# A two-branch graph layer: the first residual load waits for the last feature remainder, and gaps move the layers' weights and operands

**Trace summary.** How to read it: one execution, slowest core, us unless ns; L and a number is a source line. 1 busy time by engine, 2 the same in 40 slices (tenths; PEclk the granted TensorE clock), 3 DMA queues, 4 the chain that set the end, 5 groups by cost and what they waited for, 6 DMA issues and landing times.

```text
span 407.5 us, 4833 instructions
## 1 busy us (share of the span) xinstructions
PE 401.8 (99%) x1757; PEld 326.6 (80%) x1757; DVE 219.6 (54%) x267; ACT 220.4 (54%) x258; POOL 8.4 (2%) x19
## 2 busy tenths in 40 slices
PE   7999999999999999999999999999999999999997
PEld 2688888888888888888888888888888888888886
DVE  3899887655455335552645517445273444755223
ACT  4977768648474623555434555334564335766034
POOL 0000000000000000000100001000000000000100
PEclk9999999999999999999999999999999999999999
DMA  8998884643645174335473335653265541740100
GB/s 268 420 407 333 310 328 179 241 173 136 220 187 167 66 257 174 121 126 201 168 295 141 127 144 203 260 202 121 88 257 207 206 191 40 269 170 2 51 0 27
DMA packets 14030, 76.22 MB, mean 187 GB/s; under 512 B 1920, under 2 KB 2176, under 8 KB 6080
## 3 DMA queue, kind: packets, MB, share of 16 engines
q1 hardware_dynamic: 12240, 71.18, 46.3%
q0 software_dynamic: 1200, 3.93, 3.0%
q10 hardware_dynamic: 576, 0.92, 0.7%
HBM read 73.93 MB, written 2.10 MB: 187 GB/s over the span
## 4 chain that ended last, share of the span: by engine, by line
PE 96%; DMA 2%; DVE 1%; SPq 1%; issue 0%; DVEq 0%
PE acc L576 24%; PE acc L579 24%; PE acc L575 24%; PE second_acc L579 3%; PE second_acc L575 3%; PE second_acc L576 3%; PE hidden L576 3%; PE hidden L575 3%; PE hidden L579 3%; PE second_acc L593 2%; DMA x_rows<-x_tiles 2%; PE acc L593 2%; PE merged L576 1%; PE merged L575 1%; PE merged L579 1%; PE hidden L734 0%
## 5 line engine op out<-in xcount | busy, mean ns | idle before, releaser
L575 PE MATMUL acc<-adj_hi,feat_lo 128*128 128x512 f32 x432 | 168.6, 390 | 0.0
L576 PE MATMUL acc<-adj_hi,feat_hi 128*128 128x512 f32 x432 | 168.5, 390 | 0.0
L579 PE MATMUL acc<-adj_lo,feat_hi 128*128 128x512 f32 x432 | 168.5, 390 | 0.0
L412 DVE TENSOR_TENSOR adj_lo<-adj_raw,adj_hi 128x2048 fp32r<-128x2048 f32 x48 | 108.3, 2288 | 37.9 <-ACT adj_hi L253 37.0
L253 ACT ACTIVATE adj_hi<-adj_raw 128x2048 fp32r<-128x2048 f32 x48 | 90.3, 1925 | 17.8 <-PE acc L579 15.9
L418 DVE TENSOR_TENSOR act_lo<-act_f,act_hi 128x512 fp32r<-128x512 f32 x60 | 41.0, 690 | 106.0 <-ACT act_f L273 105.9
L575 PEld LDWEIGHTS acc<-adj_hi,feat_lo 128*128 128x128 f32 x432 | 81.1, 188 | 17.5
L579 PEld LDWEIGHTS acc<-adj_lo,feat_hi 128*128 128x128 f32 x432 | 81.1, 188 | 17.2
L576 PEld LDWEIGHTS acc<-adj_hi,feat_hi 128*128 128x128 f32 x432 | 81.1, 188 | 17.2
L272 ACT ACTIVATE act_hi<-hidden,bias 128x512 fp32r<-128x512 f32 x45 | 30.9, 687 | 96.7 <-PE hidden L579 96.7
L472 DVE TENSOR_TENSOR adj_lo<-adj_raw,adj_hi 128x2048 fp32r<-128x2048 f32 x14 | 31.7, 2290 | 5.3 <-ACT adj_hi L291 5.3
(11 more groups left out here) (82 smaller groups left out, 223.6 us busy)
## 6 DMA issues: line engine op xcount, KB each, us to landing
adj_raw<-adj_tiles SPq DMA_DIRECT2D x62, 1024.0 KB, 5.4
x_rows<-x_tiles SPq DMA_DIRECT2D x16, 256.0 KB, 7.3
x_res<-x_t POOLq DMA_DIRECT2D x8, 256.0 KB, 6.7
out_t<-y_sb POOLq DMA_DIRECT2D x7, 256.0 KB, 2.3
adj_raw<-adj_second SPq DMA_DIRECT2D x2, 512.0 KB, 8.4
adj_raw<-adj_first ACTq DMA_DIRECT2D x3, 256.0 KB, 6.5
w_raw<-w_t SPq DMA_DIRECT2D x1, 512.0 KB, 5.9
adj_raw<-adj_first SPq DMA_DIRECT2D x1, 256.0 KB, 6.9
```

What stands on the lines that cost most here:

```text
L412: nc.vector.tensor_tensor(adj_lo[:, u % RING, :], adj_raw[:, u % RING, :], f32(adj_hi[:, u % RING, :]), ALU.subtract).then_inc(lo_made, 1)
L575: nc.tensor.matmul(out, lhs_lo, rhs_hi, start=start, stop=False)
L576: nc.tensor.matmul(out, lhs_hi, rhs_hi, start=False, stop=False)
L579: return nc.tensor.matmul(out, lhs_hi, rhs_lo, start=False, stop=stop)
```

**Timings so far.**

| what | value |
|---|---|
| median of three runs | 408.54 us (408.41 to 408.58) |
| the profiled execution: its own time, its span | 409.09 us, 407.5 us |
| TensorE busy | 401.8 us, 99% of the span |
| VectorE, ScalarE busy | 219.6 us, 220.4 us, 54% each |
| the chain of work that ended last | 96% TensorE, 2% DMA, 1% VectorE |
| DMA | 76.22 MB, mean 187 GB/s |
| granted TensorE clock | 9 tenths or more in all 40 slices |
| last feature remainder of the first branch | starts at 71.6 us |
| first add of residual rows | starts at 115.9 us |

**Reference program.**

```python
h = jnp.maximum(_layernorm(x, axis=-1), 0.0)

def _cxin_conv(x, a, eps, W, b):
    ax = a @ x
    h = ax + (1.0 + eps[0]) * ax
    for i in range(3):
        h = jax.nn.relu(h @ W[i].T + b[i])
    return h

out1 = _cxin_conv(h, adj, eps1, W1, b1)
out2 = _cxin_conv(x2, adj, eps2, W2, b2)
return x + jnp.concatenate((out1, out2), axis=1) @ Wm.T + bm
```

**Patch.** The first load of `x_res` gets a wait: it starts when the remainders of all eight feature units of the first branch are made. In SBUF, unused tiles (`gap...`) are put ahead of `w_raw` and ahead of `act_f`, so that the places of `w_raw`, `w_hi` and `w_lo`, and those of `act_f`, `act_hi`, `act_lo`, `x_res` and `y_sb`, have 128 as the remainder by 512 bytes in each partition. The tiles ahead of them stay where they are.

```diff
+    LINE, OPERAND_AT = 512, 128
...
+        def place(at, line):
+
+            base = -(-nc.sbuf_base // 32) * 32
+            if (at - base) % line:
+                sb(f"gap{base}", [P, (at - base) % line // 4])
...
         shift = sb("shift", [P, JB])
+
+        place(OPERAND_AT, LINE)
         w_raw = sb("w_raw", [P, MATS, D])
         w_hi = sb("w_hi", [P, MATS, D], F32R)
         w_lo = sb("w_lo", [P, MATS, D], F32R)
...
         ln_eps = sb("ln_eps", [P, 1])
 
+        place(OPERAND_AT, LINE)
         act_f = sb("act_f", [P, 2, CW])
         act_hi = sb("act_hi", [P, 2, CW], F32R)
         act_lo = sb("act_lo", [P, 2, CW], F32R)
...
         @block.gpsimd
         def _(pool):
 
+            pool.wait_ge(feat1_lo_made, U)
             pool.dma_start(x_res[:, :], x_t[:, 0:CW]).then_inc(res_loaded, 16)
```

**Forecast.** TensorE was taken to bound the kernel, so opening waits and matmul spacing set the end: 408.5 - 0.8 (opening) - 0.4 (gaps) = 407.3 us, range 406.2 to 408.3.

**Effect.** The kernel now needs 0.86% less time.

The changed kernel took 404.80 us (404.66 to 405.74, four runs) against 408.56 us for the kernel before (408.41 to 408.59): a ratio of 0.9914, 95% interval 0.9896 to 0.9931. It is 3.8 us faster, where 1.2 us had been forecast. The profiled execution took 404.87 us.

A forecast was written before the change was run, and what follows sets the result against it.

The forecast's parts named there:

- TensorE is never idle behind its opening: Whole kernel: TensorE never waits again after its start, so the end moves by opening waits and matmul spacing.
- The opening: TensorE's first waits, 1.33 and 0.47 us: with the residual load put off, loads come 0.6 to 1.3 us earlier; 0.8 taken.
- The reason given: At the start: the residual load shares DMA engines with the awaited loads, taking 1.4 us of each engine.
- the gaps' term: Layer and merge matmuls: 135 and 42, each 6 ns slower, 1.1 us in all if operand place matters; 0.4 us counted.
- a third, 0.4 us: Layer and merge matmuls: the part of 1.1 us counted as won, since contention might set the spacing instead.
- contention with ScalarE and VectorE: Rival for layer spacing: with a late first piece, at most 0.2 us won, 408.3 us; chance 0.28 for within 0.2%.

**Why the prediction was wrong.**

The kernel was forecast at 407.3 us, in a range from 406.2 to 408.3, and took 404.8 us. The direction was right and the size was not.

- That TensorE is never idle behind its opening, so that a saving in the opening or in the spacing reaches the end whole, held: the span of the profiled execution fell by 4.2 us (their own times are 409.09 and 404.87 us), of which 1.73 us are in the stretch up to the first layer matmul and 2.45 us in the stretch from there to the tail, the matmuls of 128 columns at the end.
- The opening, forecast at 0.8 us out of 0.6 to 1.3, was about right in size. With the wait of the residual load alone the kernel gained 0.87 us (ratio 0.9974, interval 0.9962 to 0.9985); what the whole change gained beyond the 2.45 us was 1.3 us in one comparison (408.56 to 404.80) and 1.0 us in another (408.75 to 405.26). The reason given holds in part. The residual load, wanted only at 116 us, did take the DMA engines from the pieces that TensorE waited for, and it cost more than its bytes: from 5.5 to 7 us its 42 packets took 0.32 us each against 0.09 us for those of another queue, and the engines moved 183 GB/s instead of 395. But the pieces can come late without it: in one execution with the load held back TensorE still waited 1.1 us for one, against 1.33 us before. So how much TensorE gets back varies between executions, and that 0.8 us came so near is in part luck.
- The step that failed is the gaps' term. The prediction priced the layer and merge matmuls alone, 177 times 6 ns or 1.1 us, and then counted "a third, 0.4 us", because aggregation matmuls right behind a layer are as far apart though their operands don't move, "which speaks for contention with ScalarE and VectorE". They measured 2.45 us. With the gaps alone the kernel took 406.38 us against 408.81 us, and the stretch from the first layer matmul to the tail fell from 309.45 to 307.01 us. The 177 layer and merge matmuls gave back 1.0 us of it (232.2 to 226.7 ns); the other 1.5 us came from the aggregation matmuls behind and beside them, the very ones that were read as a sign of contention.
- What they were a sign of is the main cause of the result: TensorE's matmuls follow further apart where the tiles that it reads in turn, stationary weights and streamed operands, start at different remainders by 512 bytes. Before, adjacency and features lay at 128, weights at 416, operands at 96. With weights and operands also at 128, all matmuls follow 226.7 ns apart. It is a difference between them that costs, not the place: with all tiles at 160 they follow 226.7 ns apart too (404.75 us), and with weights at 256 and operands at 384, beside 128 for the rest, layer matmuls are back at 232.8 ns (406.43 us). Moving the weights alone or the operands alone left them at 233.6 and 232.3 ns.
- Contention with ScalarE and VectorE is not the cause. The rows of before could not settle that, since the slow matmuls behind a layer stand just where ScalarE works on the layer's result: through nine of them, from 126.74 to 128.82 us, it was busy for all 2.08 us, and VectorE for 1.37 us. But in the same place of the kernel after they are as busy (2.04 of 2.04 us, and 1.30 us), as they are over the whole span (220.4 and 219.6 us), while the spacing is even. And with the weights alone left at 416 layer matmuls stayed at 232.3 ns, although ScalarE and VectorE touch the weights only ahead of the first layer. The Trainium skill says in "SBUF — State Buffer", section "SBUF: two separate sides", that TensorE, ScalarE and VectorE's own pair of ports never wait on anyone; these runs agree.

Still open is what in TensorE makes such a difference of place cost time, and why it costs so far behind a layer (by their ends, eight matmuls before, one with weights at 256 and operands at 384). Nor is it shown between which tiles the difference counts. Wherever matmuls followed further apart, weights and operands differed from each other, and no run had both at one place and the adjacency at another, so a jump from one matmul to the next and a difference between the two tiles of one matmul are not told apart. The period isn't settled either: 128, 256 and 384 differ and are slow, so being alike by 128 isn't enough, but 256 and 512 were not told apart. One sign points to 256 without showing it: operands at 384 are alike with the 128 of the rest by 256 bytes, and that stretch took 308.45 us, as with operands at 128 and weights alone left at 416 (308.43 us).

**What to carry to other kernels.**

When TensorE is the bound, measure how far apart its matmuls start, by place in the program: groups that differ by 2% at the same shape and full clock are worth asking about, and so are their neighbours, which here held more of the cost than the group itself. Put all tiles that its matmuls read in turn at the same remainder by 512 bytes in a partition; two unused tiles of 224 and 320 bytes did that here, for 2.45 of 408.5 us. And hold back a load that is wanted late while the first loads run: its cost is the time that its packets hold the engines, not only its bytes.

**What the runs showed of the hardware.**

- In the four traces where all tiles that TensorE reads had the same remainder (128 in three, 160 in one), matmuls of 512 columns followed 226 or 227 ns apart behind 72 us and ahead of the tail, without exception. With mixed remainders they followed 225 to 241 ns apart, and those far apart stood in much the same places at each layer.
- The cost of mixing isn't a sum: weights and operands both moved gained 2.45 us in the stretch from the first layer matmul to the tail, the weights alone 0.51 us, the operands alone 1.02 us.
- Packets of GpSimd's queue took over three times as long as those of SyncE's in the same stretch (0.32 against 0.09 us from 5.5 to 7 us, for 3.1 against 2.1 KB by the rounded totals). The same load held back to 70.9 us took 0.13 us for each of its 80 packets, against 0.28 us over the whole of its run at the start; what slows them there is not known.
